# First loads of an LSTM and Fourier layer: x(0), the bias rows and x(1) through ScalarE's queue

**Profile.** One profiled execution on the slowest core, in us unless ns is written; L12 is line 12 of the kernel. 1 busy time (PEld: TensorE's weight loads), 2 busy tenths in 40 slices (PEclk: granted clock), 3 DMA queues, 4 the chain that ended last, 5 costly groups with the idle time before them and its releaser, 6 DMA issues.

```text
span 226.4 us, 2760 instructions; the slowest of 8 cores (223.0 to 226.4 us)
## 1 busy us (share of the span) xinstructions
PE 212.5 (94%) x946; PEld 174.1 (77%) x946; DVE 143.5 (63%) x298; ACT 93.5 (41%) x152; POOL 33.8 (15%) x55
## 2 busy tenths in 40 slices
PE   5969999599999999999999999999999999999980
PEld 4648887598888888888888888888888888888870
DVE  3448896998895865790449625933592367036985
ACT  3649782918950228214632165006501641135140
POOL 4010000000032311313004200400040001001253
PEclk9988999969999999999999999999999999999997
DMA  4999999434002041146302360341025002300023
GB/s 100 291 325 341 323 330 338 122 151 127 17 0 87 5 139 50 49 138 153 127 0 90 116 166 3 93 156 29 0 85 177 21 27 68 96 0 0 0 93 139
DMA packets 20424, 25.89 MB, mean 114 GB/s; under 512 B 1973, under 2 KB 11445, under 8 KB 20154
## 3 DMA queue, kind: packets, MB, share of 16 engines
q1 hardware_dynamic: 20114, 25.44, 35.1%
q10 hardware_dynamic: 296, 0.27, 0.4%
HBM read 18.89 MB, written 6.82 MB: 114 GB/s over the span
## 4 chain that ended last, share of the span: by engine, by line
PE 83%; DVE 7%; DMA 4%; ACT 1%; SPq 1%; issue 1%; POOL 1%; DVEq 0%
PE psum L484 79%; DMA x_tile<-x 4%; PE psum L556 1%; PE psum L558 1%; PE psum L451 1%; PE psum L557 1%; DVE u_lo_c L991 1%; SPq L396 1%; DVE y_late L1087 1%; DVE y_late L1109 1%; DVE x_bn L932 1%; POOL y_rstd L1290 0%; ACT u_hi_c L706 0%; POOL x_rstd L1290 0%; DVE y_offset L1081 0%
## 5 line engine op out<-in xcount | busy, mean ns | idle before, releaser
L1290 POOL TENSOR_TENSOR x_rstd<-x_ve,minus_half 128x1 f32<-128x1 f32 x16 | 13.7, 859 | 55.2 <-DVE x_ve L936 55.2
L1290 POOL TENSOR_TENSOR h_rstd<-h_ve,minus_half 128x1 f32<-128x1 f32 x8 | 4.8, 598 | 105.7 <-DVE h_ve L936 105.7
L982 DVE TENSOR_TENSOR left_lo<-xn,left_hi 128x512 fp32r<-128x512 f32 x6 | 4.1, 691 | 24.1 <-ACT left_hi L724 24.1
L765 ACT COPY psum<-bias_all 128x512 f32<-128x512 f32 x28 | 16.5, 591 | 0.9
L484 PE MATMUL psum<-w_hi,left_hi 128*128 128x512 f32 x60 | 16.6, 394 | 0.0
L484 PE MATMUL psum<-w_hi,left_lo 128*128 128x512 f32 x60 | 16.5, 391 | 0.0
L484 PE MATMUL psum<-w_lo,left_hi 128*128 128x512 f32 x60 | 16.2, 392 | 0.0
L732 ACT CAST left_hi<-gate_c 128x512 fp32r<-128x512 f32 x6 | 3.7, 622 | 30.2 <-DMA gate_c<-blocks_h 30.2
L484 PE MATMUL psum<-u_hi,left_hi 128*128 128x512 f32 x56 | 15.2, 393 | 0.0
L484 PE MATMUL psum<-u_lo,left_hi 128*128 128x512 f32 x56 | 15.1, 392 | 0.0
L484 PE MATMUL psum<-u_hi,left_lo 128*128 128x512 f32 x56 | 15.1, 392 | 0.0
(11 more groups left out here) (170 smaller groups left out, 504.4 us busy)
## 6 DMA issues: line engine op xcount, KB each, us to landing
w_lo_raw<-w SPq DMA_DIRECT2D x2, 1024.0 KB, 15.6
stage<-spectrum SPq DMA_DIRECT2D x2, 1024.0 KB, 17.7
u_lo_raw<-u SPq DMA_DIRECT2D x2, 1024.0 KB, 19.3
x_tile<-x SPq DMA_DIRECT2D x7, 256.0 KB, 4.3
xn<-blocks_x SPq DMA_DIRECT2D x24, 64.0 KB, 2.2
blocks_h<-gate_io SPq DMA_DIRECT2D x6, 256.0 KB, 2.0
gate_c<-blocks_h SPq DMA_DIRECT2D x24, 64.0 KB, 2.0
blocks_x<-xn SPq DMA_DIRECT2D x6, 256.0 KB, 2.0
```

The costliest lines, as they stand in the source:

```text
L765: act.copy(psum[:, bank_of(t, g), :], bias_all[:, g, :]).then_inc(seeded[bank_of(t, g)], 1)
L982: dve.tensor_sub(*lo_views(left_lo[side], left_hi[side], "x", t)).then_inc(x_lo_ready, 1)
L1290: pool.tensor_tensor(r[:, t, :], ve[:, t, :], minus_half[:], ALU.pow).then_inc(ready, 1)
```

**Old kernel.**

| | before |
|---|---|
| median of 3 executions | 228.15 us (227.94 to 253.69) |
| profiled execution | 228.17 us |
| its span on the slowest core (core 4) | 226.4 us |
| spans of the 8 cores | 223.0 to 226.4 us |
| TensorE busy | 212.5 us (94% of the span) |
| VectorE, ScalarE, GpSimd busy | 143.5, 93.5, 33.8 us |
| chain that ended last | TensorE 83%, VectorE 7%, DMA 4% (x_tile<-x) |
| mean granted TensorE clock, core 4 | 0.979 |

**Task.**

```python
def _lstm(input_seq, w, u, bias):
    x_proj = jnp.einsum('sbi,ih->sbh', input_seq, w) + bias
    def step(carry, xp_t):
        h_prev, c_prev = carry
        g = xp_t + h_prev @ u
        gates = jax.nn.sigmoid(g[:, :3 * H])
        c_cand = jnp.tanh(g[:, 3 * H:])
        ig, fg, og = (gates[:, :H], gates[:, H:2 * H], gates[:, 2 * H:])
        c = fg * c_prev + ig * c_cand
        h = og * jnp.tanh(c)
        return ((h, c), h)
...
x = x + _layernorm(_L0_attn_ref(_layernorm(x, axis=-1), L0_attn_w, L0_attn_u, L0_attn_bias), axis=-1)
x = x + _layernorm(_L0_ffn_ref(_layernorm(x, axis=-1), L0_ffn_w_freq_real, L0_ffn_w_freq_imag, L0_ffn_bias), axis=-1)
```

**Modification.** The load of x(0) moves from the head of SP's queue to the head of ScalarE's queue, ahead of the bias rows, and the load of x(1) moves from behind w_c in SP's queue to a place behind the bias rows in ScalarE's queue. SP's queue then begins with w_c. No other instruction is touched.

```diff
@@ sync (SP)
-            load_x(0)
             load(("w", C))
-            load_x(1)
             load(("w", I))
             load(("w", O))
             load_spectrum(0)
@@ scalar (ACT)
+            act.dma_start(x_at[0], x[0]).then_inc(x_loaded[0], 16)
             act.dma_start(bias_row[:], gate_bias.rearrange("(g n) -> g n", g=4)).then_inc(bias_loaded, 16)
+            act.dma_start(x_at[1], x[1]).then_inc(x_loaded[1], 16)
             act.wait_ge(minus_half_ready, 1)
             act.activation(warm[:], minus_half[:], ACT.Sigmoid).then_inc(warm_ready, 1)
             act.wait_ge(bias_loaded, 16)
```

**After the run.** New time over old: 1.0069, so slower.

| | before | after |
|---|---|---|
| median of 6 executions | 228.66 us | 230.09 us |
| ratio to before | | 1.0069, 95% interval 1.0042 to 1.0096 |
| profiled execution | 228.17 us | 230.24 us |
| spans of the 8 cores | 223.0 to 226.4 us | 226.3 to 228.5 us |

The kernel became 0.7% slower; the prediction was 227.0 us. Before's median is of the three executions shown above and three more beside the changed kernel. One of the six ran in a slower state of the chip, at 253.69 us, and is left out of the ratio.

The account below looks back on a forecast made before the run. The prediction took TensorE's waiting for operands in the first 16 us as the bound: 228.15, less 0.7 for earlier transposes of x(1) and 0.4 for the clock, is about 227.0 us, between 225.4 and 228.6.

Parts of the forecast that it names:

- The step that failed: At the start, x(0) shares its way with w_c, moving its statistics and the bias's low part some 0.7 us later.
- The rest of the sum: VectorE does x(1)'s statistics near 12.6, w_c's fourth piece until about 14.2, x(1)'s normalisation until 14.8; transposes near 14.9.
- Three transfers ahead of the table load: At the start ScalarE issues three transfers instead of one before its 1.28 us table load, which starts about 0.8 us later.
- The last piece of w_c at most 0.7 us later: w_c's last piece shares the DMA engines with x(1), landing at most 0.7 us later; w_c starts 0.4 us sooner.
- x(1) early, the wait before its transposes shorter: x(1) lands several us before wanted; transposes start 0.7 us earlier, TensorE's wait falls from 1.94 to about 0.6 us.
- The clock term: Behind x(1)'s wait, granted clock 0.76 over 6 us; a shorter wait may recover up to 1.4 us, 0.4 counted.
- The way to the other side: At the start w_c takes half the DMA rate, x(0) and bias come 1.5 us later, nothing makes up; 228.9 us.

**Why the prediction was wrong.**

**Main cause.** The kernel is slower because x(0) and the bias rows, which everything at the start waits for, were made to share the DMA engines with w_c. Before, SP's queue put x(0) ahead of w_c; after, both are issued at 0.8 us from two queues. The statistics of x(0) start 3.85 us later (mean of eight cores, 3.56 to 7.41 us), and TensorE's first bias product with them (5.39 to 9.24). With x(0) alone moved the kernel took 1.0068 of the time before, the whole loss (1.0069); with x(1) alone moved it took 0.9971; with w_c held back until x(0) had landed, the statistics of x(0) were back at 3.59 us (the kernel still took 1.0037, since w_c then came later).

**The step that failed** is the one that let x(0) come "some 0.7 us" later because it shares its way with w_c. The direction was right and the size wrong by a factor of five. The 0.7 us had no working behind it. Alone, x(0)'s 128 packets start within 1.1 us (1.90 to 3.04 us, means of eight cores), so an even share with w_c alone would have cost about 1.1 us, by estimate. In the changed kernel x(0)'s first packet started 1.0 us later and its packets were spread over 3.5 us. The rest of the sum nearly held: with core 4's measured 3.85 us in place of 0.7, its transposes of x(1) come at 18.05 us (it had 14.9), and they started at 18.38.

What delayed x(0) so far shows in the packets. w_c's first packets took 264 ns each between 3 and 5 us, over the eight cores, against 108 ns for x(0)'s beside them. Already the kernel before had the warning: on its core 4 the rate was 107 GB/s from 3 to 6 us, just where x(0) ends and w_c begins. With x(1) put between the two in SP's queue this stretch moved behind x(1). With contiguous tiles of x read in place of w_c, x(0) was 1.90 us late instead of 3.85 and the kernel took 0.999 of the time before. About half of the delay thus goes with w_c as the source, and the other half came with another source too. Why w_c costs more is open: its 8 KB pitch is not the reason (2.17 us late with rows of x at that pitch), and slow packets are not w's alone (with w_c held back, x(1)'s took 150 ns from 3 to 4 us, with nothing beside them).

The Trainium skill says in "DMA: Bandwidth & Descriptors", section "Queues, rings and completion order", that each DMA engine takes the queues that have work in turn, a packet at a time. The counts of started packets agree on core 1 between 5 and 6 us, with 40 of SP's queue and 42 of ScalarE's, but not between 3 and 4 us, with 43 against 3, nor over the eight cores, with 319 against 131 from 3 to 4 us and 675 against 331 from 5 to 6. The profile's packets are of at most 2 KB; whether they are the packets that the page means no run shows. Its section "Issuing engines are not separate DMA queues" says that issuing from several engines saves only issue time; the run with w_c held back agrees, since x(0) alone on the engines is as fast on ScalarE's queue (3.59 us) as it was on SP's (3.56).

**Three transfers ahead of the table load.** I expected the load 0.8 us later, and it was (1.39 to 2.22 us). It cost nothing: the table was loaded at 3.50 us, and the bias rows reached ScalarE at 7.31.

**The last piece of w_c at most 0.7 us later.** No wait shows it any more: ScalarE came to the last two pieces at 15.12 us and found them there.

**x(1) early, the wait before its transposes shorter.** (x(1) stood sixth in SP's queue, behind x(0) and the four pieces of w_c, and not fifth; nothing rests on it.) The wait did shrink, in the mean from 1.20 to 0.56 us, and the granted clock behind it stayed up on core 4 (0.76 from 16 to 22 us before, 1.00 after). The clock term, 0.4 us for a shorter wait, rested on that core. On cores 0, 1 and 6, which also had 0.77 to 0.83 there, the clock was already at 0.50, the lower of its two levels, from 10 to 16 us, ahead of that wait, and on the other four it was at 1.00 from 10 to 22 us. But with x(0) alone moved, and x(1) still behind w_c, it shrank nearly as much, to 0.75 us. Once x(0) is 3 us late, x(1) is there in time by any queue. The gain was real only with x(0) in its old place: 0.29% with x(1) alone moved, 0.32% with x(1) second in SP's queue. The transposes then started only 0.1 us earlier or not at all, instead of 0.7; more of the gain came after them, 0.4 and 0.8 us at the transposes of h(0). The 0.7 had been read from core 4 alone, where VectorE sat idle 0.99 us for x(1) and TensorE 1.94 us. Over the eight cores VectorE's idle time was 0.85 us, with none on two of them, and x(0) came 0.25 or 0.33 us later in these two runs.

**The way to the other side.** It named the right mechanism, w_c taking the engines' rate while x(0) and the bias load, with 1.5 us and 228.9 us. The delay was 3.85 us, of which 0.4 came back at x(1) and 0.9 by h(0), and the time was 230.09 us. I put the price of this way too low and so made it the less likely one.

**What to carry to other kernels.**

The order within one queue is also a priority. When the first operand that everything waits for is moved to a second queue, it loses its place ahead of the large transfers, and a queue of its own does not give it back. Move the transfer that is needed later (here x(1), or put it second in the same queue), and leave the first one alone at the head. Before pricing such sharing, read when the packets start and how long one takes in the window concerned, not the mean rate of the kernel; and read a wait on all cores, not only on the slowest.

**What the runs showed of the hardware.**

- In the first microseconds packets are slow for a while, and not only those of w. On core 1 of the changed kernel w_c's took 285 ns from 3 to 5 us; by 7.5 to 9 us SP's packets of the same core took 78 ns (203 packets, 65.7% of 24 us). With w_c held back, x(1)'s took 150 ns over the eight cores from 3 to 4 us, with nothing beside them. With contiguous tiles of x in place of w_c, SP's took 81 ns from 3 to 4 us and 174 from 4 to 5. The cause is open.
- With contiguous tiles in place of w_c, one core of each of the pairs 0 and 1, 2 and 3, 4 and 5, 6 and 7 had x(0) by 4.2 to 4.7 us and the other only by 6.4 to 6.7. The Trainium skill says in "HBM Reference", section "Specifications (TRN2)", that two cores share one memory domain and its bandwidth; whether that is the reason was not tested. In each pair the late core is the one whose own record begins 12 us before its first instruction; the record of the other begins 0.16 ms or more before it. The same holds in the changed kernel for the first packet of x(0): 3.4 to 3.7 us on the four cores with 12 us (1, 2, 4 and 7), 2.1 to 2.4 us on their partners.
- In the changed kernel the first packet of SP's queue starts at 1.8 to 1.9 us on four cores and at 2.4 to 2.6 on the other four, and x(0)'s on ScalarE's queue 0.35 to 1.37 us behind it, though both transfers were issued at 0.8. With w_c held back, x(0)'s first packet starts at 1.8 to 2.1 us. Why two issues at the same moment start later was not tested.
